# A head's values as a matmul of 104 columns in place of nine

**Trace summary.** The page is one execution under the profiler, slowest core; times in us unless marked ns, Lnnn a source line. Parts: engine busy times, 40 slices in busy tenths (PEclk is TensorE's granted clock), DMA queues, the critical chain, the costliest instruction groups (busy, mean ns, idle before and its releaser), DMA issues.

```text
span 1000.4 us, 14971 instructions
## 1 busy us (share of the span) xinstructions
PE 821.9 (82%) x4754; PEld 685.0 (68%) x4754; DVE 772.0 (77%) x1510; ACT 522.8 (52%) x1014; POOL 422.7 (42%) x261
## 2 busy tenths in 40 slices
PE   5999999882033878977987897899789789889998
PEld 3887777760021666966976696688668669778978
DVE  3655655238999899899999989998999999895222
ACT  2555555222331755566475556647555654745443
POOL 1121121017765745366374546637454662720000
PEclk8888787595555898989999898899899989989999
DMA  8900000000000000000000000000000000000000
GB/s 297 302 0 0 0 0 0 1 1 0 0 0 1 1 1 1 1 6 1 1 5 0 0 0 5 0 0 5 0 0 0 5 0 1 5 2 1 6 1 6
DMA packets 10976, 16.39 MB, mean 16 GB/s; under 512 B 664, under 2 KB 6976, under 8 KB 10688
## 3 DMA queue, kind: packets, MB, share of 16 engines
q1 hardware_dynamic: 10944, 15.99, 5.0%
HBM read 14.94 MB, written 1.05 MB: 16 GB/s over the span
## 4 chain that ended last, share of the span: by engine, by line
PE 55%; DVE 24%; issue 10%; POOL 5%; ACT 4%; DMA 1%; ACTq 0%; DVEq 0%; POOLq 0%; SPq 0%
PE banks L450 49%; DVE W_both L1288 9%; DVE region L1276 7%; PE banks L489 4%; POOL region L389 4%; DVE top_keys L1242 1%; DVE top L1255 1%; PE banks L643 1%; DVE acc L1411 1%; ACT W_both L920 1%; DMA x1T_all<-in_xT 1%; DVE sim L1234 1%; POOL W_both L399 1%; ACT region L912 1%; ACT x1T_all L857 1%
## 5 line engine op out<-in xcount | busy, mean ns | idle before, releaser
L389 POOL TENSOR_TENSOR region<-sim 128x1024 f32<-128x1024 f32 x128 | 323.1, 2542 | 127.4 <-DVE region L1276 118.2
L1276 DVE SCALAR_TENSOR_TENSOR region<-region,top 128x1024 f32<-128x1024 f32 x128 | 243.4, 1907 | 1.7 <-ACT region L912 1.7
L1288 DVE SCALAR_TENSOR_TENSOR W_both<-region,rz,W_both 128x1024 f32<-128x1024 f32 x112 | 202.1, 1804 | 0.1
L912 ACT ACTIVATE region<-region,neg_max 128x1024 f32<-128x1024 f32 x128 | 142.3, 1148 | 30.2 <-POOL region L389 26.1
L991 ACT ACTIVATE HF<-banks,lpack 128x256 f32<-128x256 f32 x256 | 105.0, 471 | 96.4 <-PE banks L450 95.8
L450 PE MATMUL banks<-HF,w_sb 128*128 128x256 f32 x512 | 130.7, 401 | 8.6 <-ACT H L958 8.6
L450 PE MATMUL banks<-cT,f_sb 128*128 128x256 f32 x512 | 133.0, 406 | 1.4 <-ACT HF L991 1.4
L450 PEld LDWEIGHTS banks<-f_sb,HF 128*128 128x128 f32 x1024 | 123.7, 192 | 3.4
L450 PE MATMUL banks<-f_sb,HF 128*128 128x128 f32 x1024 | 124.5, 275 | 0.0
L450 PEld LDWEIGHTS banks<-HF,w_sb 128*128 128x128 f32 x512 | 99.6, 204 | 25.4 <-issue 12.8
L450 PEld LDWEIGHTS banks<-cT,f_sb 128*128 128x128 f32 x512 | 101.0, 206 | 22.6 <-issue 7.8
(11 more groups left out here) (155 smaller groups left out, 1005.7 us busy)
## 6 DMA issues: line engine op xcount, KB each, us to landing
w_sb<-in_w SPq DMA_DIRECT2D x1, 2048.0 KB, 12.7
f_sb<-in_f SPq DMA_DIRECT2D x1, 2048.0 KB, 15.7
region<-in_wq SPq DMA_DIRECT2D x1, 1024.0 KB, 8.3
region<-in_wqT SPq DMA_DIRECT2D x1, 1024.0 KB, 10.1
w_sb<-in_w SPq DMA_DIRECT2D x1, 1024.0 KB, 8.3
out_x<-acc_f SPq DMA_DIRECT2D x16, 64.0 KB, 1.6
region<-in_pA SPq DMA_DIRECT2D x1, 860.5 KB, 4.7
x1T_all<-in_xT SPq DMA_DIRECT2D x1, 768.0 KB, 9.4
```

The costliest lines, as they stand in the source:

```text
L389: pool.tensor_tensor(S[h].rearrange("p (i j) -> p i j", i=NK), sim[a][:, h, :].unsqueeze(2).broadcast_to([P, NK, NK]), sim[a][:, PH + h, : ...
L912: act.activation(E[h], S[h], ACT.Exp, bias=neg_max[a][:, h:h + 1]).then_inc(h_E, 1)
L1276: v.scalar_tensor_tensor(E[h], S[h], top[a][:, h, 7:8], E[h], ALU.is_ge, ALU.mult).then_inc(h_me, 1)
L1288: v.scalar_tensor_tensor(W[a], E[h], rz[a][:, h:h + 1], W[a], ALU.mult, ALU.add).then_inc(h_w, 1)
```

**Old kernel.**

| what | before |
|---|---|
| time, median of 3 runs | 1001.57 us (996.08 to 1004.49) |
| the profiled execution: its time, and the span of its profile | 1002.19 us, 1000.4 us |
| TensorE matmuls, busy | 821.9 us (82%) |
| TensorE weight loads, busy (overlaps the matmuls) | 685.0 us (68%) |
| VectorE, busy | 772.0 us (77%) |
| ScalarE, busy | 522.8 us (52%) |
| TensorE's granted clock from 50 to 175 us, in stretches of 25 us | 0.85, 0.81, 0.80, 0.85, 0.77 |
| TensorE matmuls busy in the same stretches of 25 us | 23.97, 23.97, 23.45, 23.97, 23.97 us |

**Task.**

```python
qkv = (x @ Wqkv.T + bqkv).reshape(Bb, Ss, 3, H, HD).transpose(2, 0, 3, 1, 4)   # H = 16, HD = 8
q, k, v = (qkv[0], qkv[1], qkv[2])
attn = softmax(einsum('bhid,bhjd->bhij', q, k) / sqrt(HD), axis=-1)
coh = sigmoid(tanh(comb @ Wc1.T + bc1) @ Wc2.T + bc2).transpose(0, 2, 1)
mod = attn * coh[..., None]
mod = mod / (mod.sum(-1, keepdims=True) + 1e-08)
mod = (1.0 - fi) * mod + fi * fa[:, None, :, None]
out = einsum('bhij,bhjd->bhid', mod, v).transpose(0, 2, 1, 3).reshape(Bb, Ss, Ee)
return out @ Wout.T + bout
```

**Change tried.** Each head multiplies 104 columns of `v_aug` instead of nine, beginning at its own nine. Its results go to 104 columns of the bank, and the next head, nine columns further on, overwrites all of them but its first nine; what the last head leaves behind its nine columns is never read. `v_aug` is made longer (239 columns, all set to one at the start) so that the last head has 104 columns to read. The output's transpose and projection, and the coherence logits, move 96 columns to the right in the same bank. The waits and the order of the instructions are those of before.

```diff
+WIDE = 104
...
-        v_aug = part(NH * 9)
+        v_aug = part(9 * (NH - 1) + WIDE)
...
-                pool.tensor_tensor(heads(v_aug)[:, :, 0:HD], heads(v_stage), heads(R("bv")), ALU.add).then_inc(s_v, 1)
+                pool.tensor_tensor(heads(v_aug[:, 0:9 * NH])[:, :, 0:HD], heads(v_stage), heads(R("bv")), ALU.add).then_inc(s_v, 1)
...
-                mm(bank(6, 272, 272 + NH), thT, A("wc2T")).then_inc(s_coh, 1)
+                mm(bank(6, 368, 368 + NH), thT, A("wc2T")).then_inc(s_coh, 1)
...
-                    m = mm(bank(6, 9 * h, 9 * h + 9), ET[q][:, P * g:P * g + P], v_aug[:, 9 * h:9 * h + 9])
+                    m = mm(bank(6, 9 * h, 9 * h + WIDE), ET[q][:, P * g:P * g + P], v_aug[:, 9 * h:9 * h + WIDE])
...
-                pe.transpose(bank(6, 144, 272), o_s, A("ident")).then_inc(s_oTp, 1)
+                pe.transpose(bank(6, 240, 368), o_s, A("ident")).then_inc(s_oTp, 1)
...
-                mm(bank(6, 144, 272), A("woT"), oT).then_inc(s_x1p, 1)
+                mm(bank(6, 240, 368), A("woT"), oT).then_inc(s_x1p, 1)
...
-                mm(bank(6, 384, 512), ones, v_aug.rearrange("p (h d) -> p h d", d=9)[:, :, 0:HD]).then_inc(s_vs, 1)
+                mm(bank(6, 384, 512), ones, v_aug[:, 0:9 * NH].rearrange("p (h d) -> p h d", d=9)[:, :, 0:HD]).then_inc(s_vs, 1)
```

More of the change, by code:

```diff
@@ L852, in out_T @@
                 wait(act, s_x1p, b)
-                act.activation(oT, bank(6, 144, 272), ACT.Copy, accum_out=col(o_sum, b)).then_inc(s_oT, 1)
+                act.activation(oT, bank(6, 240, 368), ACT.Copy, accum_out=col(o_sum, b)).then_inc(s_oT, 1)
             def out_x1(b):
                 act.wait_ge(s_x1p, b + 1)
-                act.activation(cols(x1T_all, b), bank(6, 144, 272), ACT.Identity, bias=A("bout"),
+                act.activation(cols(x1T_all, b), bank(6, 240, 368), ACT.Identity, bias=A("bout"),
                                accum_out=col(x1_sum, b)).then_inc(s_x1, 1)
@@ L1141, in attend @@
                 wait(v, s_ec, b)
-                v.tensor_tensor(tl, bank(6, 272, 272 + NH), R("bc2"), ALU.add).then_inc(s_tl, 1)
+                v.tensor_tensor(tl, bank(6, 368, 368 + NH), R("bc2"), ALU.add).then_inc(s_tl, 1)
                 if more:
```

**Predicted.** TensorE was taken to bound the attention: per turn 0.7 and 1.0 us gained, less 0.35 us waiting and 0.3 us for columns, about 1.05 us; 16 turns about 17 us, so 985 us, range 974 to 998 us.

**After the run.** The kernel now needs 3.5% less time.

The kernel after took 964.82 us (median of 4 runs, 963.96 to 965.59) where the kernel before took 999.16 us (4 runs, 996.08 to 1004.49): a ratio of 0.9651, with a 95% interval of 0.9603 to 0.9699. Run once more, as a control in a later experiment, it took 972.24 us (6 runs, 965.19 to 973.42) beside 999.13 us: 0.9737, interval 0.9691 to 0.9784. The predicted 985 us, and the range down to 974 us, lie above both.

A forecast was written before the change was run, and what follows sets the result against it.

The forecast's parts named there:

- the mechanism: In attention, nine moving columns per weight load let TensorE's clock fall to 0.50; 104 columns would keep it up.
- the sum: Over the attention's 16 turns, each about 1.05 us shorter, about 17 us in all.
- The gain of a turn: Each attention turn, of about 10.6 us, gets about 1.05 us shorter.
- new waiting for ScalarE's copy: In each attention turn, the second transposes wait for ScalarE's copy of the first ones; 0.35 us taken back.
- The two gains: Per attention turn, half clock removed from eight transposes, 0.7 us, and from eight score matmuls, 1.0 us.
- The two deductions: Per attention turn, 0.35 us of new waiting for ScalarE's copy and at most 0.3 us for the added columns.
- The experts only start earlier: Behind the attention, the experts begin earlier and no other engine's work changes; no gain of their own was counted.

**Why the prediction was wrong.**

The time was 965 us (972 us in the later runs), the forecast 985 us. The direction and the mechanism were right: TensorE's granted clock rose from about 0.82 to 1.00 in the attention, and the attention took 30.4 us less. The step that failed is the sum, 16 equal turns of 1.05 us each, 17 us. Thirteen turns gave 1.59 us each, the last two with the output queries behind them gave 9.8 us together, and the experts, taken to keep their length, did not.

**The cause, as predicted.** The forecast took it that the clock falls because TensorE moves only nine columns per weight load, and that 104 columns hold it up. In the turns the granted clock rose from a mean of about 0.82 to 1.00, and the 13 turns between the same two instructions went from 140.76 to 120.13 us. With the bank's columns moved and nine columns kept, the kernel took 997.44 us beside 1000.51 us, so nothing else in the change counts beyond the noise. With half of the heads narrow, one turn happened to keep the clock at 1.00 and took 9.14 us, as in the kernel after, while another with a mean clock of 0.72 took 12.37 us: the clock makes a turn short, not the columns themselves.

**The gain of a turn, too small.** The forecast was 1.05 us: 0.7 us from the transposes and 1.0 us from the scores, less 0.35 us of new waiting for ScalarE's copy and 0.3 us for the columns. Measured are 1.59 us (20.63 us over 13). The two gains were close, 0.73 and 0.93 us. The two deductions were too big. The columns cost at most 0.16 us a turn: sixteen instructions take 1.93 to 2.01 us with 104 columns against 1.85 to 1.93 us with nine. The second transposes began 1.48 us behind the scores' start instead of 2.17 us, so 0.69 us sooner and 0.24 us less than the scores alone had gained; that is the new waiting, and with the copy put first a turn was shorter by only 0.11 us. The last turn's output transpose, 0.47 to 0.30 us, was left out. And the forecast was made on one turn of about 10.7 us, while the 13 took 10.83 us on average and three of them 11.1 to 11.5 us, because more of them was at half clock (means of 0.75 to 0.79 there, 0.82 in the turn that was read). Together these are about 7 us of the miss. Nor does the half clock always begin behind the values, as the forecast had it from that one turn: over five successive turns of the profile before, the first transposes took 1.07, 1.28, 1.53, 1.77 and 1.95 us and the second ones 1.60, 1.36, 1.11, 1.04 and 1.04 us, so it came earlier from turn to turn.

**The end of the attention, the step that failed most plainly.** The forecast counted 16 equal turns. The last two, with the queries behind them, had lost far more: their 32 last value matmuls took 6.83 us and the four query matmuls 3.76 us, against 3.72 and 1.90 us at the full clock. The end went from 27.18 to 17.41 us: 9.8 us where 1.05 us a turn had been allowed for two turns, some 7 to 8 us of the miss. The profile before had it in plain sight, a mean clock of 0.57 from 175 to 200 us. Beside 1000.51 us for the kernel before, the kernel took 978.69 us with only these two turns narrow and 991.49 us with only these two wide.

**"The experts only start earlier": false, both ways.** In the normalisation behind the attention, 32 matmuls of 32 columns met a falling clock and took 7.0 us instead of 4.3, and the step lost 1.9 us. With more columns in that step's matmuls it took 25.55 us instead of 30.47. In the experts, whose turns contain gaps of TensorE of 4.8 us and so have half-clock stretches of their own, the profiled execution was 7.8 us shorter without any change to their work. That length is not fixed by the work: in twelve profiles it was 516.8 to 524.7 us, and nearly all of the difference is one wait, of VectorE for the lookup's output, 14.0 us in the profile before and 7.0 us in the one after. The kernel after, run again, took 965 to 973 us. So of the 37.4 us between the two profiles, some 28.5 us are the change's own (30.4 in the turns and the end of the attention, less 1.9 in the normalisation); the rest, but for 0.9 us at the start, is how the experts' turns fell out in these two, and can be gone in others.

**What stays open.** Why a turn with half narrow heads sometimes keeps the clock and sometimes doesn't; why, with only the last two turns wide, the clock came down once more in the last one (its 32 wide matmuls took 5.08 us), though the kernel after kept it there; what sets the experts' length, since a delay of 1.8 us ahead of them gave 522.0 us and 973.39 us, both within what the runs without a delay span; and whether the change shifts the mean of that length at all: nine profiles with 104 columns in some or all turns had 516.8 to 523.2 us there, the three with nine columns in every head had 518.1, 524.7 and 524.7 us, so the ranges overlap.

**What to carry to other kernels.**

Where a chain of small matmuls reloads weights each time, look at the granted clock of the stretch behind it, not at the busy share: if it falls there, try more moving columns, written where the next result overwrites them. Here they cost next to nothing (0.16 us a turn at most) and paid in the transposes and scores that follow (1.59 us a turn). Price such a change from the clock of all stretches, the last turns of a loop and the stages behind it included, and not from one typical turn; and repeat the measurement, since stages that keep their own half-clock stretches come out several us longer or shorter with the same work. The same edit paid a second time in the normalisation, 4.9 us: with it and a reordered copy the kernel took 960.57 us, beside 972.24 us for the kernel after on the same chip, and 6.3 us of that are shown to be these edits'.

**What the runs showed of the hardware that was not expected.**

- TensorE was at half clock while it was hardly ever idle: busy 23.45 to 23.97 us of 25 at a mean clock of 0.77 to 0.85 with nine columns per load, and 23.3 to 23.9 us at 1.00 with 104. The Trainium skill, "TensorE: Matmul & The Clock Gate", section "HAM oscillation — how this bites in real kernels", explains a returning half clock by gaps in which TensorE idles; these rows show it without such a gap, and the 4.8 us gap in the experts' turns shows it with one.
- Mixing narrow and wide did not help in proportion. One wide matmul to two narrow ones left the clock at 0.66 to 0.77, and half of the heads wide gave turns of 9.14, 10.75 and 12.37 us in a row; the times with half of the heads wide (994.49 us) are nearly those with none (997.44 us).
- The experts' unchanged work took 516.8 to 524.7 us in twelve profiles, and one wait of VectorE, 6.9 to 14.1 us, makes up nearly all of the difference: without it the stretch is 509.8 to 510.7 us in each.
- The fall of the clock isn't tied to one place of a turn: with nine columns it came earlier from turn to turn, the first transposes going from 1.07 to 1.95 us over five turns.
